# Decoder layer: 14 token tiles ranked at the end of the cross-attention, their split parts kept by way of DRAM, and a block of the scan's matrices on GpSimd

## The edit

In the scan, the last of the four 384-wide blocks of each pass's `mat` (second head, second sequence) is multiplied on GpSimd instead of VectorE, ahead of GpSimd's other work of that pass. The tanh of x goes to the PSUM bank that x came from, so the next projection into that bank waits for the silu.

In the cross-attention, the high and low parts of the first 12 tiles are stored to DRAM block by block and loaded, once the last query projection is done, into the room of the query weights; those of tiles 12 and 13 are written there directly. After the last softmax VectorE turns the logits of 14 tiles into scores and ranks them, ahead of the last residual add.

The feed-forward part takes these parts and ranks. It transposes, splits and ranks only the last two tiles; the counts, the places and the spots come two steps of `dense(0)` earlier, and the copy of the first down weights two later. The subtraction that makes these weights' low part is issued in five pieces.

```diff
--- before
+++ after
...
+def rank_steps(dve, then, score, earlier, above, tied, first, both):
+
+
+    shape = [P, score.shape[1], score.shape[2], score.shape[2]]
+    mine = score.unsqueeze(3).broadcast_to(shape)
+    other = score.unsqueeze(2).broadcast_to(shape)
+    then(dve.tensor_tensor(above, other, mine, ALU.is_gt))
+    then(dve.tensor_tensor(tied, other, mine, ALU.is_equal))
+    then(dve.tensor_tensor(tied, tied, earlier.unsqueeze(1).broadcast_to(shape), ALU.mult))
+    then(dve.tensor_tensor(above, above, tied, ALU.add))
+    then(dve.tensor_reduce(both, above, AX_X, ALU.add))
+    then(dve.tensor_scalar(first[:, 0], both, 0.5, None, ALU.is_lt))
+    then(dve.tensor_scalar(both, both, 1.5, None, ALU.is_lt))
+    return dve.tensor_tensor(first[:, 1], both, first[:, 0], ALU.subtract)
...
             pool.wait_ge(w_stored[2], 16 * (NCT // 8))
+            def last_matrix(n):
+                pool.wait_ge(exp_done, n + 1)
+                pool.tensor_tensor(mat[:, n % 3, 1, TRI:2 * TRI], mat[:, n % 3, 1, TRI:2 * TRI],
+                                   cbm[:, n // NCT * BG + 1, :], ALU.mult).then_inc(mat_last, 1)
+
+            last_matrix(0)
             for n in range(N):
                 if n % NCT == 1 and n > 1:
                     root(n // NCT - 1)
+                if n + 1 < N:
+                    pool.wait_ge(mat_done, HPT * (n + 2))
+                    last_matrix(n + 1)
                 if n < N - 1:
...
             def tanh_x(n):
                 act.wait_ge(conv_step, (n + 1) * CONV)
-                if n >= 1:
-                    act.wait_ge(x_silu, n)
-                act.activation(th[:], xc[:, n % 2, :], ACT.Tanh).then_inc(x_tanh, 1)
+                act.activation(ps_x[n % 2][:, :], xc[:, n % 2, :], ACT.Tanh).then_inc(x_tanh, 1)
...
             def matrices(n):
                 g, u = n // NCT, n % 3
                 dve.wait_ge(exp_done, n + 1)
-                for h in range(HPT):
-
-                    dve.tensor_tensor(mat[:, u, h, :], mat[:, u, h, :],
-                                      cbm[:, g * BG:(g + 1) * BG, :].rearrange("p b t -> p (b t)"), ALU.mult)\
-                        .then_inc(mat_done, 1)
+                dve.tensor_tensor(mat[:, u, 0, :], mat[:, u, 0, :],
+                                  cbm[:, g * BG:(g + 1) * BG, :].rearrange("p b t -> p (b t)"), ALU.mult)\
+                    .then_inc(mat_done, 1)
+                dve.tensor_tensor(mat[:, u, 1, 0:TRI], mat[:, u, 1, 0:TRI], cbm[:, g * BG, :], ALU.mult)\
+                    .then_inc(mat_done, 1)
 
             def silu_x(n):
                 dve.wait_ge(x_tanh, n + 1)
-                dve.scalar_tensor_tensor(out=xs[:, n % 2, :], in0=th[:], scalar=1.0, in1=xc[:, n % 2, :],
+                dve.scalar_tensor_tensor(out=xs[:, n % 2, :], in0=ps_x[n % 2][:, :], scalar=1.0, in1=xc[:, n % 2, :],
                                          op0=ALU.add, op1=ALU.mult).then_inc(x_silu, 1)
...
             def x_proj(n):
                 pe.wait_ge(w_loaded[n % 3], 16 * (n // 3 + 1))
                 if n >= 2:
-                    pe.wait_ge(conv_step, (n - 1) * CONV)
+                    pe.wait_ge(x_silu, n - 1)
...
+                pe.wait_ge(mat_last, n + 1)
...
+        kept = (NB - 2) * TT
+        x2_dram = nc.dram_tensor("x2_parts", [2, P, KK, kept], F32, kind="Internal").ap()
...
+        def x2_parts(b):
+            if b < NB - 2:
+                return x2_hi[:], x2_lo[:]
+            return wq_hi[:, :, b * TT:(b + 1) * TT], wq_lo[:, :, b * TT:(b + 1) * TT]
...
+            def x2_store(b):
+                sp.wait_ge(f_lo_done, b + 1)
+                for n, part in enumerate(x2_parts(b)):
+                    sp.dma_start(x2_dram[n, :, :, b * TT:(b + 1) * TT], part.bitcast(F32)).then_inc(x2_stored, 16)
+
+            for b in range(NB - 3):
+                x2_store(b)
             sp.wait_ge(vw_ready, NP * HP)
             for dst, src, loaded in next_weights:
                 sp.dma_start(dst, src).then_inc(loaded, 16)
+            x2_store(NB - 3)
+            sp.wait_ge(x2_stored, 32 * (NB - 2))
+            sp.wait_ge(q_ready, NB * HP)
+            for n, part in enumerate(wq_parts):
+                sp.dma_start(part[:, :, 0:kept].bitcast(F32), x2_dram[n]).then_inc(x2_loaded, 16)
...
                 act.wait_ge(f_T_ready, b + 1)
-                if b >= 1:
+                if b == NB - 2:
+                    act.wait_ge(q_ready, NB * HP)
+                elif b >= 1:
                     act.wait_ge(logits_ready, b)
-                act.activation(x2_hi[:].rearrange("p k (q t) -> p q k t", q=TB),
+                    act.wait_ge(x2_stored, 32 * b)
+                act.activation(x2_parts(b)[0].rearrange("p k (q t) -> p q k t", q=TB),
...
+            act.wait_ge(soft_step, SCORE_IN)
+            act.activation(logits[:, 0:ranked, :], logits[:, 0:ranked, :], ACT.Exp, scale=-1.0).then_inc(exp_done, 1)
...
+            score = logits[:, 0:ranked, :]
+            dve.wait_ge(logits_done, NB - 1)
+            assert step[0] + 1 == SCORE_IN
+            then(dve.tensor_scalar(score, score, -88.0, None, ALU.max))
+            dve.wait_ge(exp_done, NT + 1)
+            then(dve.tensor_scalar(score, score, 1.0, None, ALU.add))
+            then(dve.reciprocal(score, score))
+            dve.wait_ge(consts_done, 4 + QUAD)
+            then(rank_steps(dve, then, score, earlier[:], above, tied, first[:, :, 0:ranked, :], both[:, 0:ranked, :]))
             add(NB - 1, 1)
...
-        xT_hi = sb("xT_hi", [P, KK, TOK], F32R)
-        xT_lo = sb("xT_lo", [P, KK, TOK], F32R)
-
-        earlier = sb("earlier", [P, E, E])
-        first = sb("first", [P, TOP, NT, E])
-        both = sb("both", [P, NT, E])
+        xT_hi, xT_lo = xT_parts
...
-            pool.tensor_tensor(wd_lo[:, 0], wd_raw[:], wd_hi[:, 0].bitcast(F32), ALU.subtract).then_inc(w_split, 1)
+            for it in range(IT):
+                last = pool.tensor_tensor(wd_lo[:, 0, it], wd_raw[:, it], wd_hi[:, 0, it].bitcast(F32), ALU.subtract)
+            last.then_inc(w_split, 1)
...
-            xT_high(0)
-            xT_high(1)
-            act.wait_ge(weights_loaded, 32)
+            act.wait_ge(inputs_loaded, 64)
             part_high(0)
-            xT_high(2)
-            xT_high(3)
             part_high(1)
...
-                        xT_high(TPG + 1)
+                        xT_high(0)
+                        xT_high(1)
                         for it in range(2, IT):
                             part_high(it)
-                    if d == 0 and k == 1:
+                    if d == 0 and k == 3:
                         act.activation(wd_hi[:, 0], wd_raw, ACT.Copy).then_inc(w_hi_done, 1)
                     if d == 0 and k == 1:
-                        act.wait_ge(score_step, 1)
-                        act.activation(score, score, ACT.Exp, scale=-1.0).then_inc(score_exp, 1)
-                    if d == 0 and k in TURN:
-                        xT_high(TURN[k])
-                        xT_high(TURN[k] + 1)
+                        act.wait_ge(route_step, 1)
+                        act.activation(score[:, DONE:, :], score[:, DONE:, :], ACT.Exp, scale=-1.0).then_inc(score_exp, 1)
                     if d == 0 and 0 <= k - FIRST_PIECE < PIECES:
                         next_high(k - FIRST_PIECE)
                 to_hi(HT - 1)
...
+            part_low(0)
             layernorm_stats_steps(dve, st, mv, lambda t: xres[:, t, :], range(DONE, NT), ln_stats, ln_aggr, 0)
-            xT_low(0)
-            xT_low(1)
-            part_low(0)
-            xT_low(2)
-            xT_low(3)
+            part_low(1)
             dve.wait_ge(ln_rstd, 1)
             for n in range(DONE, NT):
                 dve.tensor_scalar(xn[:, n, :], xres[:, n, :], mv[:, n - DONE, 0:1], rstd[:, n - DONE:n - DONE + 1],
                                   ALU.subtract, ALU.mult).then_inc(normed, 1)
-            part_low(1)
-            xT_low(TPG)
-            xT_low(TPG + 1)
             part_low(2)
+            xT_low(0)
+            xT_low(1)
...
-            above = xg[:].rearrange("p a (b e) -> p (a b) e", e=E).rearrange("p (t a) b -> p t a b", t=NT)
-            tied = y[:].rearrange("p a (b e) -> p (a b) e", e=E).rearrange("p (t a) b -> p t a b", t=NT)
-            shape = [P, NT, E, E]
-            mine = score.unsqueeze(3).broadcast_to(shape)
-            other = score.unsqueeze(2).broadcast_to(shape)
+            late = score[:, DONE:, :]
+            above, tied = (y[:, n, 0:LATE * E * E].rearrange("p (t a b) -> p t a b", t=LATE, a=E) for n in range(2))
 
             def logits_in():
                 dve.wait_ge(logits_ready, 1)
-                then(dve.tensor_copy(score[:, DONE:, :], ps_logit))
-                dve.tensor_scalar(score, score, -88.0, None, ALU.max).then_inc(score_step, 1)
-
-            def scores():
+                then(dve.tensor_scalar(late, ps_logit, -88.0, None, ALU.max))
+
+            def choices():
```

(132 more changed lines are left out.)

10 lines of the change are left out of this document (2 added, 8 removed).

## What the kernel has to compute

```python
def layer(x, ctx):
    x = x + mamba(layernorm(x))               # 64 heads of 64, state 128, conv of 4 taps, gated
    x = x + cross_attention(layernorm(x), ctx)  # 16 heads of 128, 4 key heads, RMS-normed q and k
    return x + experts(layernorm(x))

def mamba(u):
    z, xBC, dt = split(u @ W_in.T)
    xs, B, C = split(silu(conv(xBC)))
    y = scan(xs * softplus(dt + b), decay, B, C) + D * xs   # decay: exp of differences of running sums
    return rms(y * silu(z)) * norm_w @ W_out.T

def experts(u):                               # 2,048 tokens
    scores = sigmoid(u @ w_router.T)          # 8 of them
    top_w, top_i = top_k(scores, 2)
    top_w = top_w / sum(top_w)
    routed = sum(top_w[r] * expert(top_i[r], u) for r in range(2))
    shared = sum(expert_s(j, u) for j in range(2))
    return routed + shared                    # an expert: (silu(u Wg) * (u Wu)) Wd, inner size 640
```

## Baseline

| | us |
|---|---|
| median of 3 executions | 1702.9 (1699.85 to 1706.84) |
| the profiled execution, own time | 1701.57 |
| the profiled execution, span | 1699.8 |
| TensorE busy (95% of the span) | 1608.0 |
| VectorE busy (77%) | 1311.0 |
| ScalarE busy (72%) | 1223.0 |
| GpSimd busy (35%) | 601.8 |

### Profiler output for the unedited kernel

One profiled execution on the slowest core, in us unless ns is written; L12 is line 12 of the kernel. 1 busy time (PEld: TensorE's weight loads), 2 busy tenths in 40 slices (PEclk: granted clock), 3 DMA queues, 4 the chain that ended last, 5 costly groups with the idle time before them and its releaser, 6 DMA issues. The chain is left out here.

```text
span 1699.8 us, 28898 instructions
## 1 busy us (share of the span) xinstructions
PE 1608.0 (95%) x9892; PEld 1286.0 (76%) x9892; DVE 1311.0 (77%) x2048; ACT 1223.0 (72%) x2531; POOL 601.8 (35%) x469
## 2 busy tenths in 40 slices
PE   5489999999999999999999999999968989999999
PEld 3367777777777777777777677877757889999888
DVE  7969999999999999999999865667657533333355
ACT  4679999999999999999999576566624324444331
POOL 1413343433434333333333411311121653334461
PEclk9679999999999999999999999999989999999999
DMA  8956444444444444444443100000104233223231
GB/s 321 393 226 246 171 150 173 150 153 170 151 172 149 154 169 151 166 156 155 169 152 147 56 1 1 2 1 2 47 29 146 90 131 116 90 92 112 81 94 56
DMA packets 74268, 220.30 MB, mean 130 GB/s; under 512 B 8848, under 2 KB 29584, under 8 KB 72464
## 3 DMA queue, kind: packets, MB, share of 16 engines
q1 hardware_dynamic: 68464, 192.38, 31.8%
q0 software_dynamic: 5664, 26.09, 4.4%
HBM read 184.62 MB, written 33.82 MB: 129 GB/s over the span
## 5 line engine op out<-in xcount | busy, mean ns | idle before, releaser
L624 POOL TENSOR_TENSOR m_gT<-m_gy,m_zs 128x512 f32<-128x512 f32 x128 | 166.5, 1301 | 534.4 <-DVE m_gy L794 534.4
L753 DVE SCALAR_TENSOR_TENSOR m_xc<-banks,k_cw,m_xc 128x510 f32<-128x510 f32 (+2 forms) x384 | 285.4, 743 | 15.0 <-ACT m_xc L665 5.9
L850 PE MATMUL banks<-pair_hi,m_wxz 128*128 128x512 f32 x680 | 243.5, 408 | 2.5 <-DMA m_wxz<-w_split 2.5
L893 PE MATMUL m_ps_out<-k_won,m_gT 128*128 128x256 f32 x1024 | 242.3, 379 | 3.6 <-POOL m_gT L624 2.0
L765 DVE TENSOR_TENSOR m_mat<-m_mat,k_cbm 128x768 f32<-128x768 f32 x256 | 232.5, 950 | 2.7 <-ACT m_mat L686 2.7
L893 PEld LDWEIGHTS m_ps_out<-k_won,m_gT 128*128 128x128 f32 x1024 | 193.7, 190 | 36.7 <-POOL m_gT L624 3.3
L881 PE MATMUL m_ps_y<-m_mat,m_xdt 128*64 128x256 f32 (+1 forms) x2048 | 194.7, 332 | 0.0
L686 ACT ACTIVATE m_mat<-m_mat 128x1536 f32<-128x1536 f32 x128 | 188.5, 1472 | 0.0
L881 PEld LDWEIGHTS m_ps_y<-m_mat,m_xdt 128*64 128x64 f32 x2048 | 126.8, 136 | 80.0 <-issue 42.3
L677 ACT ACTIVATE m_mat<-m_a_all,k_cum 128x256 f32<-128x256 f32 x340 | 170.5, 501 | 0.2 <-PE m_ps_y L881 0.2
L635 POOL TENSOR_TENSOR m_g_sum<-m_g_sum,m_g_sq 128x512 f32<-128x512 f32 x124 | 163.1, 1315 | 5.2 <-ACT m_g_sq L692 5.1
(11 more groups left out here) (307 smaller groups left out, 3691.5 us busy)
## 6 DMA issues: line engine op xcount, KB each, us to landing
m_wxz<-w_split SPq DMA_DIRECT2D x85, 512.0 KB, 3.4
m_a_all<-a_by_head SPq DMA_DIRECT2D x85, 512.0 KB, 4.3
k_w_first<-w_split SPq DMA_DIRECT2D x43, 512.0 KB, 3.4
k_a_first<-a_by_head SPq DMA_DIRECT2D x43, 512.0 KB, 4.3
w_split<-p_w_hl SPq DMA_DIRECT2D x15, 1024.0 KB, 8.7
raw<-in_w_gate_up POOLq DMA_DIRECT2D x9, 1280.0 KB, 6.4
raw<-in_w_xz SPq DMA_DIRECT2D x16, 512.0 KB, 7.2
raw<-in_w_down POOLq DMA_DIRECT2D x9, 640.0 KB, 7.7
```

Of the source, the lines that this page charges most:

```text
L624: pool.tensor_tensor(gT[:, n % 2, :], gy[:, n % 2, :], zs[:, n % 2, :], ALU.mult).then_inc(g_done, 1)
L753: dve.scalar_tensor_tensor(out=out[:, :, k:], in0=ps[:, :, 0:SEQ - k], scalar=cw[:, c, TAPS - 1 - k:TAPS - k], in1=out[:, :, k:], op0=ALU. ...
L850: last = pe.matmul(ps[:, :], w, a, start=m == 0, stop=m == len(terms) - 1)
L893: last = pe.matmul(ps_out[:, q * HID:(q + 1) * HID], gT[:, n % 2, q * P:(q + 1) * P], won[:, c, :], start=c == 0 and q % 2 == 0, stop=c == ...
```

## Measured

About level: a run takes 0.48% less time than it did.

The changed kernel takes 1693.81 us (1691.31 to 1695.23, 6 executions) against 1702.08 us (1698.97 to 1706.84, 6 executions) beside it: a ratio of 0.9952, with a 95% interval of 0.9938 to 0.9966, or about 8 us less. The span of the profiled execution went from 1699.8 to 1691.9 us. On the page, VectorE's busy time went from 1311.0 to 1254.0 us, GpSimd's from 601.8 to 731.8, TensorE's from 1608.0 to 1603.2.

What follows compares the result with a forecast made beforehand. It took TensorE, busy 794.97 of 800 us, to pace the scan, and the gain to lie in the first expert: 10.4 us saved, 2.5 given back, 8 us, with the scan 10, so 1693 us, range 1681 to 1703.

Steps and rivals of the forecast that it cites:

- the scan's part would give 2 us: Scan, 128 passes: VectorE sheds about 0.45 us a pass, nearly all becoming idle time; 2 us gained at ramp and group ends.
- the ranking would delay the last residual add by 4.5 us and the first expert matmul by 2.5 us: Handover: ranking 14 tiles, some 7 us, starts 3 us before the add did; add slips about 4.5, matmul about 2.5 us.
- storing and loading the split tokens would cost nothing: Split tokens' stores and loads: they find an idle DMA and cost nothing.
- the first expert would be 10.4 us shorter: First shared expert: of 15.4 us over the second, transposes, copy waits, counts wait and last gathered-rows wait go; about 10.4 saved.
- The two transposes, the logits and the counts: First shared expert: remaining two transposes with late logits and counts, about 2.5 us left of the 15.4 us difference.
- another 2.5 us for waits and a slower clock together: First shared expert: about 2.5 us of waits and slower clock left of the 15.4 us difference.
- the forecast had 10: Whole kernel: 10.4 us saved in the first expert, 2.5 given back, makes 8 us; with the scan 10.
- the half per cent that I held for less likely than a larger gain: Whole kernel: within 0.5% given 0.37, faster by over 0.5% given 0.54, slower by over 0.5% given 0.09.

## Afterwards

### Why the prediction was right in its total, and where its terms were off

The forecast was 1693 us, and 1693.8 us were measured. The main cause of the measured gain is the first shared expert's stage, which took 91.1 us where it took 98.7. TensorE's waits inside it fell from 9.0 to 0.6 us: its choices are ready when TensorE comes to them (a wait of 0.4 us, where it was 2.7), the scattered rows are there when they are read (no wait, where it was 2.6), and 3.7 us of waits for the copies of transposed tiles are gone. With the ranking of all tiles put back into that stage, and the counts and places that follow it, TensorE waited 6.1 us for the choices and 2.7 us for the rows, the stage took 100.1 us, and the kernel took 0.9977 of the time before instead of 0.9952. So sparing the transposes did not by itself shorten the stage; it took the early ranking too. The early ranking with the transposes kept was not run.

Point by point:

- That the scan's part would give 2 us, at the ramp and the ends of groups, since a TensorE pass holds next to no wait on VectorE: right in place and size. With it alone on the kernel before, two passes at the start and the end of the scan (near 162 and 936 us) lay 773.5 us apart instead of 775.25, all of it at three ends of groups (14.63 us instead of 15.20 each) and none in the steady pass of 6.57 us; the last passes gave 0.4 us more. The 0.4 us a pass that VectorE saved became a wait for TensorE's y, 54.7 us in all, where it was 1.5. The kernel's time moved too little to show it: 0.9990 (0.9977 to 1.0002).
- That the ranking would delay the last residual add by 4.5 us and the first expert matmul by 2.5 us: right. The ranking steps took 1.09 us each; counted from the start of the last attention matmuls, the add came after 7.81 us, where it had been 3.76, so 4.05 us later, and the first expert matmul after 10.02 us, where it had been 7.72, so 2.3 us later. With the ranking put back that matmul came after 5.98 us: the ranking costs the handover 4.0 us, and the stored parts, which spare the four tiles' transposes at the start, give 1.7 us of that back.
- That storing and loading the split tokens would cost nothing: nothing in the trace is against it. TensorE's 6.3 us of standing still ended with the split of the first weights and not with a transfer, and from the scan's pass near 935 us to the last attention matmuls it took 326.2 us, where it had taken 327.0.
- That the first expert would be 10.4 us shorter: this term was set too large. It was 7.6 us shorter. The two transposes, the logits and the counts took 2.2 us, where I had left 2.5 for them. I had counted another 2.5 us for waits and a slower clock together, and the clock alone took 2.4 of that, with 0.6 us of waits on top: after 6.30 us of standing still TensorE's first 12 matmuls took 5.26 us where they had taken 2.84. The clock granted over ten microseconds there was 0.66, a mixture of the full level of 2.4 GHz and the lower one of 1.2 GHz; from the second to the twelfth these matmuls stood 0.427 us apart, and the next ones, behind the transposes, 0.23, so the 12 ran at the lower level. The Trainium skill (TensorE: Matmul & The Clock Gate, section "Wait — 56ns, not 53.3ns?") puts the starts of 512-wide matmuls 426.7 ns apart while the array is cold, and the trace agrees. The next point takes 1.5 us more; the rest of the 2.8 us, some 1.1, I cannot place. A single trace shows this stage no closer than about 2 us: the kernel before with the scan's part alone has the same stage and took 100.5 us, with a pause of 2.6 us that the profile puts to no releaser.
- What I had not seen at all: the experts now read the split tokens where the scan had them, 160 bytes per partition lower than the first expert's own copies had lain, and there TensorE takes one 512-wide matmul every 0.233 us, not every 0.227. With 160 unused bytes put ahead of them (and everything behind moved by 256 bytes) the second expert's first 120 matmuls were back from 27.99 to 27.23 us. Over the 240 such matmuls of a shared expert that is 1.5 us, 3 us for the two, that the change gave away; the second expert went from 83.3 to 84.8 us, where I had forecast no change.
- So the expert stages, with the handover, came 4 us short of the forecast, and the total still came near, in part by luck: the profiled execution was ahead by 4.2 us when the last attention matmuls began, where I had counted 2. Of these 2.1 us are the scan's part, as counted; 1.5 us stood at the start of the scan, where the kernel with the scan's part undone was ahead as well, so they are not due to it, and whether the change has any share in them was not settled. The other 0.6 us stand behind the scan. The total is better than its terms.
- The gain was about 8 us, where the forecast had 10: it set out from 1702.9 us, and the kernel before took 1702.1 beside the changed one. The measured ratio, 0.9952, lies just inside the half per cent that I held for less likely than a larger gain.

By the ratios, the scan's part is worth about 1.7 us, the earlier ranking, with the counts and places that come earlier by it, about 4.3 us, and what is then left, the tokens kept by way of DRAM with the transposes that this spares, about 2.2 us, net of the 3 us that their place cost. Each ratio is known to about 2 us either way, so these shares are rough, and the last is a remainder that no run measured by itself.

### What to carry to other kernels

Ask of a chain of small steps what waits for its end: ranking early cost TensorE 4 us of standing still and a start at the lower clock, and paid because scatter and gather hung on it. Here the work taken from VectorE, nearly as busy as TensorE, turned into a wait of the same size, and that new wait (0.48 us a pass, for TensorE's y) says who paced it. Taking work out of a stage need not shorten it: with the transposes gone but the ranking still inside, the stage was no shorter than before. When a stage reads its operand from another buffer, compare the time of equal rows of matmuls before and after, as a few ns each add up to microseconds (6 ns on 240 matmuls here).

### What was unexpected of the hardware

In the shared experts TensorE's rate on 512-wide fp32r matmuls changed by 2.6% with a shift of 160 bytes in the place of their moving operand (the tokens that stream past the loaded weights): 13.99 us for 60 of them with the two tensors at bytes 66,816 and 83,200 of a partition by the programs' own layout, 13.63 us at 66,976 and 83,360. The weights lay at the same byte in the kernels before and after, with the faster place before and the slower one after; in the run with unused bytes they moved as well, by 256. In the scan the same shift did next to nothing (a pass of 6.567 us in the mean, where it was 6.573). What property of the address it is, and why the scan differs, is open.
